# Other beats for six of the sixteen score maxima of a chunk in a fused attention and feed-forward kernel

## What was changed

The six units that ran at beats 2, 3, 4, 5, 10 and 11 run at beats 0 to 5. The shift row of the second pair goes from beat 11 to beat 5. Chunks 0 and 1 keep their own tables. No instruction is added or removed.

```diff
-MAX_AT = [-10, -9, -8, -7, -6, -5, -4, -3, -2, -1, 2, 3, 4, 5, 10, 11]
-SHIFT_AT = [-3, 11]
+MAX_AT = [-10, -9, -8, -7, -6, -5, -4, -3, -2, -1, 0, 1, 2, 3, 4, 5]
+SHIFT_AT = [-3, 5]
```

## The program it belongs to

```python
# x (4, 2048, 512), ctx (4, 154, 512), 16 heads of 32
def attention(x, ctx):
    q = heads(x @ Wq.T + bq)
    k, v = heads(split(ctx @ Wkv.T + bkv))
    att = softmax(q @ k.T / sqrt(32))
    return merge(att @ v) @ Wo.T + bo
def ffn(x):
    h = relu(x @ w1.T + b1)                    # 512 -> 2048
    hq, wq = quantize(h, 4, 3), quantize(w2, 4, 3)
    return quantize(hq @ wq.T + quantize(b2, 5, 10), 5, 10)
x = x + tanh(g_xattn[0]) * attention(layernorm(x), ctx)
x = x + tanh(g_ffn[0]) * ffn(layernorm(x))
```

## Baseline

| | |
|---|---|
| time, median of 3 (lowest to highest) | 1613.96 us (1610.55 to 1615.25) |
| the profiled execution's own time | 1612.67 us |
| its span | 1610.9 us |
| PE (TensorE matmul) busy | 1533.0 us, 95% |
| DVE (VectorE) busy | 944.7 us, 59% |
| ACT (ScalarE) busy | 813.1 us, 50% |
| POOL (GpSimd) busy | 877.4 us, 54% |
| mean granted TensorE clock | 0.987 |

### Profiler output for the unedited kernel

The page is one execution under the profiler, slowest core; times in us unless marked ns, Lnnn a source line. Parts: engine busy times, 40 slices in busy tenths (PEclk is TensorE's granted clock), DMA queues, the critical chain, the costliest instruction groups (busy, mean ns, idle before and its releaser), DMA issues.

```text
span 1610.9 us, 23580 instructions
## 1 busy us (share of the span) xinstructions
PE 1533.0 (95%) x8576; PEld 694.5 (43%) x8576; DVE 944.7 (59%) x1297; ACT 813.1 (50%) x1196; POOL 877.4 (54%) x919
## 2 busy tenths in 40 slices
PE   7875999999999999999999999999999999999998
PEld 4421444444444444444444444444444444444443
DVE  7787465675756566564656656465665656446231
ACT  4665664635545463555546455554645455454411
POOL 3788464554736455474646547464654746445320
PEclk9997999999999999999999999999999999999999
DMA  8356463544544454344435444344543434333120
GB/s 335 94 156 147 135 144 103 140 105 115 112 132 100 113 135 103 105 114 137 103 110 135 113 99 110 125 101 125 136 114 102 110 120 102 99 99 85 43 53 26
DMA packets 252856, 186.70 MB, mean 116 GB/s; under 512 B 160013, under 2 KB 209477, under 8 KB 251077
## 3 DMA queue, kind: packets, MB, share of 16 engines
q1 hardware_dynamic: 252740, 185.19, 42.9%
HBM read 99.95 MB, written 51.59 MB: 94 GB/s over the span
## 4 chain that ended last, share of the span: by engine, by line
PE 72%; DVE 13%; POOL 5%; issue 5%; DMA 1%; ACT 1%; SPq 1%; DVEq 0%; ACTq 0%
PE ring L514 52%; PE ring L708 8%; PE m_ps L616 4%; DVE y L1014 3%; PE s_ps L646 2%; DVE bns L1039 2%; DVE resid L1056 2%; PE y_ps L674 2%; DVE xn L1065 1%; PE d_ps L663 1%; POOL rs L1161 1%; POOL x L1149 1%; DVE smax L992 1%; PE s_ps L639 1%; DVE resid L1026 1%
## 5 line engine op out<-in xcount | busy, mean ns | idle before, releaser
L514 PE MATMUL ring<-late_a,w 128*128 128x512 f16 x3072 | 703.8, 380 | 7.2 <-issue 7.2
L514 PEld LDWEIGHTS ring<-late_a,w 128*128 128x128 f16 x3072 | 297.8, 98 | 355.0 <-issue 23.7
L815 ACT ACTIVATE late_b<-ring,b_sb,wsc 128x512 fp8e4<-128x512 f32 x256 | 199.3, 779 | 419.8 <-PE ring L514 419.8
L1123 POOL TENSOR_TENSOR pmain<-p,pmain 128x512 f16<-128x512 f32 x256 | 303.8, 1189 | 177.4 <-ACT p L793 175.8
L992 DVE TENSOR_REDUCE smax<-m_ps 128x4 f32<-128x616 f32 x256 | 203.4, 795 | 209.5 <-PE m_ps L616 209.2
L1014 DVE RECIPROCAL y<-d_ps 128x256 f32<-128x256 f32 x128 | 223.5, 1746 | 97.3 <-PE d_ps L666 95.1
L793 ACT ACTIVATE p<-s_ps,prob_log,sc 128x512 f32<-128x512 f32 x320 | 247.9, 775 | 0.9 <-POOL pleft L1123 0.9
L708 PE MATMUL ring<-w,late_b 128*128 128x512 fp8e4 x1024 | 229.7, 381 | 1.5 <-ACT late_b L815 0.9
L790 ACT ACTIVATE pmain<-s_ps,prob_log,sc 128x512 f16<-128x512 f32 x256 | 198.2, 774 | 5.9 <-PE s_ps L646 5.7
L1123 POOL TENSOR_TENSOR pleft<-p,pleft 128x512 f16<-128x512 f32 x64 | 76.6, 1197 | 213.0 <-ACT p L793 213.0
L514 PE MATMUL ring<-wo,yT 128*128 128x512 f16 x768 | 175.1, 381 | 0.0
(11 more groups left out here) (149 smaller groups left out, 1413.8 us busy)
## 6 DMA issues: line engine op xcount, KB each, us to landing
qstack<-q_rows SPq DMA_DIRECT2D x192, 128.0 KB, 3.0
pstack<-left_rows SPq DMA_DIRECT2D x192, 128.0 KB, 2.6
xin<-in_x SPq DMA_DIRECT2D x64, 256.0 KB, 3.3
q_rows<-qparts SPq DMA_DIRECT2D x32, 512.0 KB, 2.8
left_rows<-pleft SPq DMA_DIRECT2D x64, 256.0 KB, 2.5
resid<-in_x SPq DMA_DIRECT2D x64, 256.0 KB, 3.1
out_x<-resid SPq DMA_DIRECT2D x64, 256.0 KB, 2.3
resid<-in_w_t SPq DMA_DIRECT2D x5, 1024.0 KB, 6.2
```

The source lines that it names most:

```text
L514: last = pe.matmul(dst, lhs(a, k), rhs(b, k), start=(k == 0 and p == 0), stop=(k == n_k - 1 and p == 2))
L815: nc.scalar.activation(hT[:, j, :], ring_bank("h", c, j)[:], ACT.Relu, bias=b1_sb[:, j:j + 1], scale=wsc[:, j // 4, 1:2], saturate=False). ...
L1123: nc.gpsimd.tensor_tensor(part[:, 1, :], p32[:, n % 2, :], part[:, 0, :], ALU.subtract).then_inc(prob_lo, 1)
```

## Measured

New time over old: 0.9863, so faster.

The changed kernel takes 1590.36 us (median of 4 runs, 1589.18 to 1590.98) against 1612.43 us of the kernel before, run beside it: a ratio of 0.9863, with a 95% interval of 0.9852 to 0.9875. That is 22.1 us less. The span of the profiled execution falls from 1610.9 to 1589.2 us; TensorE's busy time stays (1532.4 us after, 1533.0 before), so what went away is standing.

A forecast was written before the change was run, and what follows sets the result against it. The prediction took TensorE to bound the kernel, busy 1533.0 of 1610.9 us. Removing 14 waits of 1.86 us, less about 0.5 us each given back, left 14 x 1.36 = 19 us: 1595 us, range 1587 to 1605.

The forecast's parts named there:

- One wait per chunk goes: At beat 11 of chunks 2 to 15, the unit's 1.86 us wait for beat 10's reduction goes: 26 us at most.
- The units' own time on TensorE only moves: The units of beats 10 and 11 take 0.26 us each on TensorE; moving them saves nothing.
- About 0.5 us per chunk is given back: The third feed-forward product newly waits about 0.5 us for the addition that frees its bank.
- At beats 0 to 3 VectorE keeps up: From unit 10 to 13 VectorE needs 7.7 us, TensorE three beats of about 3.1 us: margin 1.5 us.
- the shift ends ahead of the first residual: The shift, moved earlier, should still end before the first residual of beat 5.
- The strongest other way: Late GpSimd layer-norm deviation holds VectorE before a reduction; TensorE waits 2.5 us per chunk at beats 2 to 4: 1623 us; slower 0.05.
- The sum: Over chunks 2 to 15, 14 x 1.36 = 19 us is left after the give-back; forecast 1595 us.

## Looking back

### Why the prediction was right, and where its terms were off

The main cause of the 22.1 us: in each of the chunks 2 to 15 TensorE stood in front of the last unit of maxima at beat 11, because VectorE's reduction of the unit before it came behind a normalisation, for which VectorE itself stood 1.22 us until GpSimd's deviation was there, and two additions of the feed-forward output. That wait is 1.85 to 1.87 us in twelve chunks, 2.05 us in chunk 2 and 1.42 us in chunk 15. With the two last units and the second shift row left where they were and the other four moved as in the change, the kernel took 1611.86 us against 1612.08 us of the kernel before beside it, and the wait stood in its trace at 1.86 us again. With all six units moved and only the shift row put back to beat 11, it took 1590.45 us, the time of the changed kernel. These two differ in the last two units alone.

- *One wait per chunk goes, 14 x 1.86 = 26 us at most.* Right: TensorE's waits for these reductions fell from 47.7 to 21.1 us in total, by 26.6 us. Measured between starts the place lost 2.02 us, a little more than the 1.86 us of idle time that the record of the wait shows.
- *The units' own time on TensorE only moves.* Right for the change: TensorE's busy time is 1533.0 us before and 1532.4 after.
- *About 0.5 us per chunk is given back, because the third feed-forward product needs a bank that an addition frees late.* Right in place and size: the product starts 0.46 us late and 0.06 us behind the end of that addition. The prediction left out a second one, 0.08 us for the second product, which waits for a residual. Two runs confirm the standing time: with the last unit of maxima put back at beat 10, the unit stands in it (a period of 91.80 us instead of 92.09, 1587.4 us), and with the second layer norm's statistics taken from half the columns, less work for VectorE, the period falls to 91.80 us too.
- *At beats 0 to 3 VectorE keeps up: 7.7 us for it against 9.3 for TensorE, a margin of 1.5 us; and the shift ends ahead of the first residual.* Right: VectorE took 7.50 us (674.36 to 681.86), the unit came at 683.12 us, which is a margin of 1.26 us, and the shift ended 1.3 us ahead. The strongest other way, a deviation from GpSimd that comes late, so that VectorE stands in front of a reduction and TensorE waits 2.5 us per chunk, did not come: VectorE waited 0.27 us for the deviation, and TensorE not at all at beats 2 to 4 of chunk 7, which these numbers are from.
- *The sum: 14 x 1.36 = 19 us, to 1595 us.* The step that was off is the size of this term. The twelve full periods of chunks 3 to 14 gave 17.55 us (1122.80 us before, 1105.25 after), 1.46 us each, since the loss before was 2.02 us and not 1.86. Chunk 2's period gave 3.15 us: its wait had been followed by a stretch at a granted clock of 0.81, which cost 1.67 us and is gone, and for which the prediction had no term. Chunk 15's period gave 1.99 us, 0.52 of it because its last two units, 0.26 us each, now run ahead of it and no chunk follows. Together that is 22.7 us. The opening, up to the first projection of chunk 2's period (at 227.43 us before and 228.40 us after), went 0.97 us the other way: 0.52 us are the two units of chunk 2 that now run in it, and the other 0.45 us have no cause shown; the openings of the six kernels traced lie between 226.03 and 228.40 us. So the spans of the two profiled executions differ by 21.7 us, and the medians of the times by 22.1.

What the earlier shift row is worth stays open below 0.3%: with it put back to beat 11, TensorE waited for it in three chunks, 1.5 us in all, and the medians (1590.45 and 1590.36 us) agree within their intervals.

### What to carry to other kernels

When a single buffer between two in-order engines makes a wait, look at what the consumer has queued ahead of the release, not at how busy it is: VectorE was busy 59% of the time, and the loss that the change removed came from one reduction per chunk, queued behind other work at one beat. Count the cost from start to start of the engine that bounds, because the idle time in the record of a wait can be shorter than what is lost (1.86 against 2.02 us here), and ask of the next instruction in line what it waits for, since that sets what is given back. Work that only moves is free when it is put where the bounding engine would stand anyway: with one unit of 0.26 us per chunk put into such a place a period took 91.80 us instead of 92.09, and the run 1587.4 us instead of 1590.4.

### What the runs showed of the hardware

A wait can be followed by a lower clock, and then costs more than its length. In the kernel before, at chunk 2, the granted clock was 1.00 over the 20 us ahead of the wait, TensorE busy throughout, then TensorE stood 2.05 us, and from 250.10 to 259.00 us the granted clock was 0.81: part of the matmuls ran at the lower level, 1.2 GHz, the longest listed with 634 ns against a median of 379, and the rest at 2.4 GHz. The kernel with four units moved and the last two left at beats 10 and 11 had the same wait of 2.05 us and again 0.81 behind it, while the four kernels traced without this wait showed 1.00 there. The Trainium skill, in "TensorE: Matmul & The Clock Gate", section "HAM oscillation — how this bites in real kernels", tells of a kernel whose waits for data throttle TensorE again and again. The rows of chunk 2 agree with 0.81; the twelve later waits of 1.85 to 1.87 us, each followed by 1.00 (the first from 345.40 to 353.00 us), show that it need not happen. Why the one wait was followed by the lower level and the others were not stays open.

VectorE's normalisations in SBUF take 0.54 to 0.55 us when no GpSimd instruction runs beside them. Those that started while a longer one (over 0.3 us) ran ended 0.27 to 0.29 us behind the end of that instruction, wherever in it they had started: so in 68 of 69 cases in the changed kernel from 230 us on (0.35 us in the other). One of them took 0.82 us, behind an instruction that ended at 704.81 us. In the kernel with the second layer norm's statistics taken from half the columns the one at the same place took 1.09 us, behind an instruction that ended at 700.92 us. The Trainium skill, in "GPSIMD Engine Reference", section "1. Specifications", states that GpSimd shares its SBUF interfaces with VectorE, with contention in VectorE's two-port modes; these lengths fit it, though no row shows in which mode a normalisation ran. So time saved on VectorE just ahead of such an instruction can be lost in it: half the columns made each statistic 0.26 us shorter, and that normalisation 0.27 us longer.
